# Last node stage of a four-layer graph network: where aggregate, node attribute and gate are applied

**Profile.** How to read it: one execution, slowest core, us unless ns; L and a number is a source line. 1 busy time by engine, 2 the same in 40 slices (tenths; PEclk the granted TensorE clock), 3 DMA queues, 4 the chain that set the end, 5 groups by cost and what they waited for, 6 DMA issues and landing times.

```text
span 6237.0 us, 96593 instructions
## 1 busy us (share of the span) xinstructions
PE 4116.5 (66%) x19079; PEld 3169.3 (51%) x19079; DVE 4099.3 (66%) x12820; ACT 2446.3 (39%) x4998; POOL 4042.3 (65%) x4997
## 2 busy tenths in 40 slices
PE   2688888888566677755556877555589995333333
PEld 1466666666455444445554544455545554333333
DVE  2688888888699545468886455455556664555555
ACT  1233333333255433336664333366644442222223
POOL 2567777777244688867677888688877884444444
PEclk9778777787687788866557888766689997666666
DMA  6311111111388322235553222355522222333332
GB/s 198 100 34 36 36 34 36 35 35 36 99 233 234 100 53 53 53 104 165 160 164 85 54 55 55 100 178 178 180 61 61 62 62 79 101 101 104 105 101 91
DMA packets 760874, 594.35 MB, mean 95 GB/s; under 512 B 307759, under 2 KB 643135, under 8 KB 760720
## 3 DMA queue, kind: packets, MB, share of 16 engines
q1 hardware_dynamic: 603152, 449.29, 24.3%
q0 software_dynamic: 157568, 143.55, 9.7%
HBM read 361.87 MB, written 245.17 MB: 97 GB/s over the span
## 4 chain that ended last, share of the span: by engine, by line
DVE 24%; PE 23%; issue 20%; POOL 18%; DMA 6%; ACT 3%; SPq 3%; POOLq 1%; DVEq 0%; ACTq 0%
PE ps L1176 6%; POOL agg L822 5%; POOL nrs L876 3%; PE ps L1400 3%; DMA agg<-OUT,scid 3%; PE ps L1260 3%; POOL G L792 3%; PE ps L1286 2%; DVE nbs L1892 2%; DMA es_in<-in_edge_attr 2%; DVE angk L1825 2%; PE ps L1348 2%; SPq L680 1%; DVE R L1841 1%; PE ps L1290 1%
## 5 line engine op out<-in xcount | busy, mean ns | idle before, releaser
L822 POOL DMA_INDIRECT agg<-OUT,scid x800 | 1045.2, 1306 | 329.6 <-issue 253.0
L1176 PE MATMUL ps<-ident,X 128*128 128x128 f32 x1176 | 291.5, 396 | 1118.0 <-POOL XR L891 1058.4
L1561 DVE TENSOR_TENSOR PR<-ps,WT 128x500 f32<-128x500 f32 (+1 forms) x500 | 329.6, 676 | 713.1 <-PE ps L1348 689.8
L1176 PEld LDWEIGHTS ps<-ident,X 128*128 128x128 f32 x1176 | 191.8, 201 | 1158.5 <-issue 1158.5
L1400 PE MATMUL ps<-nwm,WT 128*128 128x128 f32 (+1 forms) x3136 | 709.1, 399 | 0.0
L1400 PEld LDWEIGHTS ps<-nwm,WT 128*128 128x128 f32 x3136 | 665.2, 299 | 2.3
L792 POOL DMA_INDIRECT G<-tab_a,gidx x400 | 516.7, 1292 | 140.6 <-issue 134.5
L1286 PE MATMUL ps<-rb,PR 128*125 128x193 f32 (+2 forms) x1600 | 539.0, 424 | 95.5 <-ACT O L1057 43.0
L1124 ACT COPY WT<-ps 128x640 f32<-128x640 f32 x392 | 271.3, 692 | 835.8 <-PE ps L1176 835.2
L792 POOL DMA_INDIRECT Y<-in_x,gidx x300 | 413.2, 1377 | 208.6 <-issue 208.3
L912 POOL TENSOR_TENSOR R<-R,X 128x768 f32<-128x768 f32 x98 | 145.2, 1482 | 505.9 <-DVE R L1841 505.9
(11 more groups left out here) (257 smaller groups left out, 11056.0 us busy)
## 6 DMA issues: line engine op xcount, KB each, us to landing
X<-tab_a SPq DMA_DIRECT2D x196, 322.0 KB, 3.7
agg<-zeros SPq DMA_DIRECT2D x24, 1568.0 KB, 19.1
AG<-agg SPq DMA_DIRECT2D x98, 384.0 KB, 3.0
tab_a<-Y SPq DMA_DIRECT2D x100, 322.0 KB, 4.1
AG<-agg SPq DMA_DIRECT2D x98, 328.0 KB, 4.1
AG<-agg SPq DMA_DIRECT2D x98, 324.0 KB, 3.3
AG<-agg SPq DMA_DIRECT2D x98, 322.0 KB, 3.3
X<-tab_b SPq DMA_DIRECT2D x98, 322.0 KB, 3.8
```

Of the source, the lines that this page charges most:

```text
L822: gp.indirect_dma_start(agg[:, :], bass.IndirectOffsetOnAxis(ap=scid[b][:, j:j + 1], axis=0), OUT[b][:, j, :], None, bounds_check=AROWS - ...
L1176: return pe.transpose(dst, src, ident[0:parts, 0:parts])
L1561: ve.tensor_tensor(PR[c][0:w, :], psF[0:w, c, 0:EC], wT[tr.b][c][0:w, 0:EC], ALU.mult)\
```

**Starting point.**

| What | Value |
|---|---|
| PE, VectorE, ScalarE, GpSimd busy over the whole span | 66%, 66%, 39%, 65% |
| N3, 5700 to 5900 us: busy us of 200 for PE, VectorE, ScalarE, GpSimd | 72.80, 106.59, 55.41, 82.62 |
| the same stretch: granted PE clock, DMA | 0.67 of full, 100 GB/s |
| 4800 to 4980 us (in E3): PE busy 169.31 us of 180, granted clock | 0.99 |
| busiest DMA slice of the page (two of 40 slices) | 234 GB/s |
| one N3 trip, PE on the critical chain: transposes, weights (160 wide), weights (64 wide) | 1.30, 2.05, 0.41 us |
| one N3 trip, VectorE: scalar add L1888, vector add L1889, statistics L1892, wait, L1899 | 0.42, 0.67, 1.01, 0.24, 0.38 us |
| one N3 trip, ScalarE: copy of transposes, sigmoid (384 wide), four normalizations | 0.69, 0.52, 1.74 us |
| one N3 trip, GpSimd: L903, L875, L876, L877, L878, L891 | 0.52, 0.41, 1.15, 0.24, 0.20, 0.29 us |
| one N3 trip, DMA: `AG` and `X` in, rows out | 384, 322, 320 KB |

**Reference program.**

```python
sc_s = s @ sc_ws * a * _inv(S_IN)                      # s: 64 scalars, v: 32 vectors, a: node_vec1
sc_v = jnp.einsum('nci,cd->ndi', v, sc_wv) * a[:, :, None] * _inv(V_IN)
o_s = agg_s @ lin2_ws * a * _inv(S_MID)                # agg_*: sums over a node's edges
o_v = jnp.einsum('nci,cd->ndi', agg_v, lin2_wv) * a[:, :, None] * _inv(V_MID)
pre_s = sc_s + o_s                                     # 96 wide
pre_v = sc_v + o_v                                     # 32 x 3
scalars = jax.nn.silu(pre_s[:, :64])
gates = jax.nn.sigmoid(pre_s[:, 64:96])
gated = gates[:, :, None] * pre_v
...
x = _layernorm(x + concatenate([scalars, gated]))      # axis=-1, eps 1e-5
```

**Patch.** In N3, PE first multiplies `AG` by the identity into the PSUM banks (two matmuls of 384 columns), and the weight matmuls accumulate on top. GpSimd's `times_attr`, VectorE's `before_gates` and the tile `R3` are gone. ScalarE reads the PSUM banks with four sigmoids, one per row, scaled by the node attribute. VectorE's `update` reads the PSUM banks with eight scalar_tensor_tensor operations (sum times attribute times gate) that write `R`, then adds `X`; it frees the PSUM banks after the eighth, where before `before_gates` freed them.

```diff
                     src = XA[q][:, :] if l == 0 else X[q][:, :, ATTR]
                     gp.tensor_copy(Y[q][:, :, ATTR], src).then_inc(S["a_done"], 1)
-                def times_attr(tr):
-                    b, q = tr.b, tr.m
-                    gp.wait_ge(S4["nldx"][q], node_dma(l, tr, PERX))
-                    gp.sem_inc(go, 1)
-                    gp.wait_ge(S["ob_used"], cnt(ph, "ob_used", tr))
-                    gp.sem_inc(go, 1)
-                    gp.tensor_tensor(R3[b][:, :, :], R3[b][:, :, :],
-                                     X[q][:, :, ATTR:ATTR + 1].broadcast_to((NP, T, 192)), ALU.mult)\
-                      .then_inc(S["gate_in"], 1)
                 def coefs(tr):
...
                     coefs(Trip(0, 0))
                     plus_row(Trip(0, 0))
-                if l == 3:
-                    times_attr(Trip(0, 0))
                 def node_trip(tr):
                     if l and tr.has(2, NTRIPS):
                         rest_rows(tr.shift(2))
-                    if l == 3 and tr.has(1, NTRIPS):
-                        times_attr(tr.shift(1))
                     if l in (1, 2) and tr.has(1, NTRIPS):
...
                     last.then_inc(S["ag_done"], 1)
                 def gates(tr):
-                    ac.wait_ge(S["gate_in"], cnt(ph, "gate_in", tr))
-                    ac.activation(SGN[tr.b][:, :, :], R3[tr.b][:, :, 96:192], ACT.Sigmoid).then_inc(S["sig_done"], 1)
+                    b, q = tr.b, tr.m
+                    ac.wait_ge(S4["nldx"][q], node_dma(l, tr, PERX))
+                    ac.wait_ge(S["ob_full"], cnt(ph, "ob_full", tr))
+                    for j in range(T):
+                        o = 192 * (j % 2)
+                        last = ac.activation(SGN[b][:, j, :], NPO[b][:, j // 2, o + 96:o + 192], ACT.Sigmoid,
+                                             scale=X[q][:, j, ATTR:ATTR + 1])
+                    last.then_inc(S["sig_done"], 1)
                 for g in range(AHEAD[l]):
...
                     if tr.has(-2, NTRIPS):
                         pe.wait_ge(S["ob_used"], cnt(ph, "ob_used", tr.shift(-2)))
+                    if l == 3:
+                        pe.wait_ge(S4["nlda"][tr.m], node_dma(l, tr, PERA))
+                        for k in range(2):
+                            dst = NPO[b][:, k, 0:2 * w].rearrange("p (t f) -> p t f", t=2)
+                            pe.matmul(dst, ident[:, :], AG[tr.m][:, 2 * k:2 * k + 2, 0:w], start=True, stop=True)
                     for j in range(T):
                         o = w * (j % 2)
                         pe.matmul(NPO[b][:, j // 2, o + 32:o + w], NT[b][:, j * NP:(j + 1) * NP], nwm[l][:, :],
-                                  start=True, stop=True)
+                                  start=l < 3, stop=True, skip_group_check=l == 3)
                     for k in range(2):
                         dst = NPO[b][:, k, 0:2 * w].rearrange("p (t f) -> p t f", t=2)[:, :, 0:32]
                         last = pe.matmul(dst, NT[b][:, T * NP:NTW], nwr[l][:, 64 * k:64 * k + 64],
-                                         start=True, stop=True)
+                                         start=l < 3, stop=True, skip_group_check=l == 3)
                     last.then_inc(S["ob_full"], 1)
...
                       .then_inc(S["ang_done"], 1)
                     c.end()
-                def before_gates(tr):
-                    b, q = tr.b, tr.m
-                    ve.wait_ge(S4["nlda"][q], node_dma(l, tr, PERA))
-                    ve.wait_ge(S["ob_full"], cnt(ph, "ob_full", tr))
-                    ve.tensor_tensor(by_bank(R3[b], 0, 192), ob(b, 0, 192), by_bank(AG[q], 0, 192), ALU.add)\
-                      .then_inc(S["ob_used"], 1)
                 def update(tr):
...
                     else:
                         ve.wait_ge(S["sig_done"], cnt(ph, "sig_done", tr))
-                        r3 = R3[b]
-                        ve.tensor_tensor(r3[:, :, 96:F], r3[:, :, 96:F], SGN[b][:, :, 0:CS], ALU.mult)
-                        r4 = r3[:, :, 0:96].rearrange("p t (d c) -> p t d c", d=3)
-                        c.step(ve.tensor_tensor(r4, r4, bc(SGN[b][:, :, CS:96].unsqueeze(2), (NP, T, 3, CV)),
-                                                ALU.mult))
-                        ve.tensor_tensor(r[:, :, 0:CS], r3[:, :, 96:F], x[:, :, 96:F], ALU.add)
-                        c.step(ve.tensor_tensor(r[:, :, CS:F].rearrange("p t (c d) -> p t d c", d=3), r4,
-                                                x[:, :, 0:96].rearrange("p t (d c) -> p t d c", d=3), ALU.add))
+                        for j in range(T):
+                            ve.scalar_tensor_tensor(r[:, j, 0:CS], NPO[b][:, j // 2, 192 * (j % 2) + 96:192 * (j % 2) + F],
+                                                    x[:, j, ATTR:ATTR + 1], SGN[b][:, j, 0:CS],
+                                                    op0=ALU.mult, op1=ALU.mult)
+                        for j in range(T):
+                            ins = ve.scalar_tensor_tensor(
+                                r[:, j, CS:F].rearrange("p (c d) -> p d c", d=3),
+                                NPO[b][:, j // 2, 192 * (j % 2):192 * (j % 2) + 96].rearrange("p (d c) -> p d c", d=3),
+                                x[:, j, ATTR:ATTR + 1], bc(SGN[b][:, j, CS:96].unsqueeze(1), (NP, 3, CV)),
+                                op0=ALU.mult, op1=ALU.mult)
+                        ins.then_inc(S["ob_used"], 1)
+                        ve.wait_ge(S["ob_used"], cnt(ph, "ob_used", tr))
+                        ve.tensor_tensor(r[:, :, 0:CS], r[:, :, 0:CS], x[:, :, 96:F], ALU.add)
+                        rv = r[:, :, CS:F].rearrange("p t (c d) -> p t d c", d=3)
+                        c.step(ve.tensor_tensor(rv, rv, x[:, :, 0:96].rearrange("p t (d c) -> p t d c", d=3), ALU.add))
                     for j in range(T):
...
                     coefs(Trip(0, 0))
                     coefs(Trip(0, 1))
-                if l == 3:
-                    before_gates(Trip(0, 0))
                 def node_trip(tr):
                     if l == 0 and tr.has(2, NTRIPS):
                         agn(tr.shift(2))
-                    if l == 3 and tr.has(1, NTRIPS):
-                        before_gates(tr.shift(1))
                     update(tr)
...
```

More of the change, by code:

```diff
@@ L121 @@
                          coef_done=int(_l == 1), co_done=int(_l in (1, 2)), ag_done=int(_l in (1, 2)),
-                         t2_done=int(_l in (1, 2)), gate_in=int(_l == 3),
+                         t2_done=int(_l in (1, 2)),
                          sig_done=int(_l == 3), gpn=3)
@@ L127 @@
                     N0=dict(d_norm=2, dve=1, gp=0), N1=dict(dve=2, gp=0, d_norm=7), N2=dict(dve=2, gp=2, d_norm=1),
-                    N3=dict(dve=3, gp=0, d_norm=0)).items():
+                    N3=dict(dve=2, gp=0, d_norm=0)).items():
     PER[_ph].update(_n)
@@ L452, in gnn_kernel @@
         T2B = AGN
-        R3 = pair("R3", [NP, T, 192])
         SGN = pair("SGN", [NP, T, 96])
@@ L478, in gnn_kernel @@
             "ag_done",
-            "gate_in", "sig_done", "a_done", "xr_done", "dve", "gp", "gpn", "d_norm", "d_in", "d_post",
+            "sig_done", "a_done", "xr_done", "dve", "gp", "gpn", "d_norm", "d_in", "d_post",
             "d_fin")}
```

**Effect.** Faster: a run takes 7.3% less time than it did.

The changed kernel took 5791.89 us (5778.59 to 5800.73, 4 runs) against 6241.64 us for the kernel before: ratio 0.9274, interval 0.9249 to 0.9300. It is faster by 450 us.

What follows compares the result with a forecast made beforehand. A ring of single steps in the last node stage, about 10.2 us a trip, was the bound; once opened, the longest engine gives likeliest 5.1, so 98 x 5.1 saved is 500 us: 5740 us, range 5690 to 5870.

Steps and rivals of the forecast that it cites:

- The ring as the bound: Last node stage: waits among PE, VectorE's add and GpSimd's product and copy form a loop, about 10.2 us a trip, 98 trips.
- VectorE at 4.6 us a trip: Last node stage after the change: four PSUM operations at 0.84 us, remaining adds and statistics, some 0.2 for waits.
- The longest engine should set the trip: Last node stage after the change: with GpSimd's wait gone, the slowest engine sets 4.6 to 6.5 us a trip, likeliest 5.1.
- PE's price: Four added PE instructions of 384 columns cost about 2.7 us; PE's trip 6.5 us, its block about half if granted more.
- The DMA at 4.5 us a trip: Last node stage: a trip's 1026 KB at the best seen 234 GB/s takes 4.5 us.
- The way to slower: Last node stage: two pairs of PSUM banks fail to overlap, 10.5 us a trip in series, 6270 us; slower given 0.02.

**Why the prediction was right, and where its sum was off.**

**Main cause.** The change is fast because it cuts a ring, hardly because it takes work away. In the last node stage of the kernel before, GpSimd's program put the attribute product of the next trip ahead of the copy XR that PE needs for its transposes; the product waited for VectorE's add, the add for PE's sum, the sum for PE's transposes and those for the copy. Every trip therefore took the whole round, 10.13 us. With nothing but that copy made one trip earlier, and every add and product kept, the kernel before fell from 6235.49 to 5809.11 us, 426 us of the 450 that the change brings. With nothing put back into the changed kernel but one wait of GpSimd a trip, for PE's sum, it rose from 5791.89 to 6121.24 us.

**The ring as the bound: right.** The prediction added up the round at 10.2 us, and the trace of before has 10.13. The terms were read off that same trace, so the sum alone proves little; the run that cut the ring and kept the work does.

**VectorE at 4.6 us a trip: right.** The four operations of 96 columns were put at 0.84 us from another stage and took 1.01; the four of 64, bounded by the same 0.84, took 0.84. A trip of VectorE without stalls is 4.4 us.

**"The longest engine should set the trip": the step that failed.** After the cut, a longer ring took over, one that spans three trips: inverse deviation and copy XR on GpSimd 3.01 us, PE's block 6.45, sigmoids 1.06, the normalization that frees VectorE's output buffer 1.64 (there are three such buffers), hand-over 0.18, VectorE's update 4.68; together 17.02 us, 5.67 a trip. The trip measured 5.61 where 5.1 was forecast, and 98 times that half microsecond is the 50 us between the forecast of 5740 and 5792. With the copy XR one trip earlier in the changed kernel as well, the trip fell to 4.47 us and the time to 5679.67 us: there the longest engine does set it, with VectorE busy 92%. That the time lies within 5690 to 5870 us is in part luck: the ends of that range are VectorE's 4.6 us and PE's 6.5 us a trip, and the measured 5.6 comes from a path that the prediction did not have.

**PE's price: both levels were named rightly, but not which one counts.** PE's trip was put at 6.5 us at the pace of before and about half when granted more. The ring's block took 6.45 us, at 0.50 to 0.54 of full clock, and it is the one that comes after PE's idle 2.8 us; the block after it ran at 1.00, its four aggregate instructions in 1.46 us instead of 2.77. The stage's granted clock rose from 0.67 only to 0.80, and to 1.00 in the run that had no such idle. The Trainium skill (TensorE: Matmul & The Clock Gate, What's actually happening) calls the low level the default and says that activity releases it; the trace of the changed kernel agrees, with 0.50 behind the idle stretch and 1.00 behind the busy one.

**The DMA at 4.5 us a trip: no bound that was met.** The prediction took 234 GB/s as the DMA's best. The run with the trip at 4.47 us moved 234 to 236 GB/s and no engine waited for it; one stretch of 3.1 us in the changed kernel moved 283.

**What the work taken away is worth.** With GpSimd's wait put back, the changed kernel is still 6235.49 - 6121.24 = 114 us faster than the old one; the ring that is then closed has no add and no product in it, and takes 9.04 us a trip against 10.13. With both kernels' rings cut by the earlier copy, the changed one is 5809.11 - 5679.67 = 129 us faster, and the trips are 5.70 and 4.47 us, 1.2 us apart. The changed kernel as it stands is only 17 us ahead of the old one with the copy moved, and the runs of the two overlap (5778.59 to 5800.73 and 5791.51 to 5817.54 us): the ring over three trips hides the other 112.

Those 1.2 us a trip are about what the strided product lost beside GpSimd's product. The trace of the kernel before has it with that product beside it in every trip but the last. First GpSimd's product in one trip, then the strided product of the last trip, which has none beside it:

```profile
5703.30 1.48 POOL L912 TENSOR_TENSOR R<-R,X 128x768 f32<-128x768 f32 x1 [5.21 <-DVE R L1841]
...
6225.86 0.55 DVE L1885 TENSOR_TENSOR R<-R,SGN 128x384 f32<-128x384 f32 x1
```

In the first of these trips the strided product began at 5703.37 us, GpSimd's ran from 5703.30 to 5704.78, and the strided one ended at 5705.20 after 1.83 us, 0.42 us past the end of GpSimd's; alone it took 0.55 us. GpSimd's attribute copy, begun before the strided product ended, took 0.52 us, and 0.19 in the changed kernel. The Trainium skill (SBUF — State Buffer, Who interferes with whom) says that a VectorE instruction with two SBUF inputs contends with a GpSimd instruction that reads SBUF, and calls the port pair that they share an exclusive lock. These rows agree, 1.83 us beside GpSimd's product against 0.55 without. Less the 1.28 us between the two, VectorE's 5.70 us a trip would be 4.42 (an estimate), about the 4.47 of the changed kernel: its eight operations from PSUM take VectorE about as long (0.84 + 1.01 us) as the add and the two products that they replace (0.92 + 0.41 + 0.55). No run took the collision away by itself. In the kernel before it lay off the ring, where VectorE waited 4.5 us a trip for PE.

**The way to slower: did not happen.** It had the two pairs of PSUM banks failing to overlap, since they are now held through sigmoid and gating. PE waited for VectorE to free a pair 26 times in some 80 trips, 22.0 us in 450. Of the sum behind it, 10.5 us a trip, the four sigmoids were put at 1.7 us and took 1.03.

**What to carry to other kernels.**

When no engine is near full and the same few waits recur in every trip, follow them round: if the chain comes back to its start, its length divided by the number of trips it spans is the trip, and starting one step a trip earlier in a program may bring as much as taking work out. After a cut, look for the next ring before taking the longest engine as the bound: in-order programs and rings of buffers make one that spans as many trips as the work runs ahead. In that sum take PE at the pace that a trace shows behind its own idle, and not at its mean over the stage.

**What the runs showed of the hardware that was not expected.**

How long PE had idled did not alone tell the pace at which it resumed. In the changed kernel the four transposes behind 2.86 us of idle took 1.09 us. In the run with GpSimd's wait put back they took 1.08 us behind 3.64 us of idle and 0.63 behind 3.88, and behind the same 3.61 us they took both:

```profile
5434.93 1.09 PE L1175 MATMUL ps<-ident,X 128*128 128x128 f32 x4 [3.61 <-POOL XR L890]
...
5491.00 0.63 PE L1175 MATMUL ps<-ident,X 128*128 128x128 f32 x4 [3.61 <-POOL XR L890]
```

PE's aggregate instructions of 384 columns took 2.77 us for four at half clock and 1.46 us at full. Eight f32 matmul instructions stand in the trace for the four weight matmuls of a trip, and four for the two of the aggregate, so these f32 matmuls count twice; the five f32 transposes of a trip stand there as five.
